# One fused attention and feed-forward layer on eight cores: two kinds of loads on another queue, two PSUM copies on ScalarE, and four staging buffers in place of two

## The chip, the cores and the metric

The kernel runs on one Trainium2 chip, on all 8 of its cores. Each core does the whole layer for one batch element, with weights of its own in its inputs; the cores exchange nothing. Times are device microseconds of the slowest core.

## The reference

Per core: x is 4096 tokens x 1024. It is normalised; from that come a multi-head attention with a low-rank key and value path, and a gated feed-forward whose weights are rounded to three values and whose activations are rounded to 8 bits. Both are added to x.

```python
xn = _layernorm(x, axis=-1)                       # x: (8, 4096, 1024)
# attention: 8 heads of 256, rank 64
q = xn @ Wq.T;  kv = xn @ Wkv_down.T
k = kv @ Wk_up.T;  v = kv @ Wv_up.T
attn = softmax(q k^T / 16);  out = (attn v) @ Wo.T
# feed-forward, inner size 4096
_weight_quant(w): scale = 1 / clip(mean(|w|), 1e-5);  clip(round(w*scale), -1, 1) / scale
_act_quant(x):    scale = 127 / clip(max|x| over the row, 1e-5);  clip(round(x*scale), -128, 127) / scale
ffn = bitlinear(silu(bitlinear(xn, w_gate)) * bitlinear(xn, w_up), w_down)
return x + attention + ffn
```

## The kernel before

The program is a list of operations, each given to one of five engines by `p.add(engine, function, reads, writes)`. Each engine carries out its own operations in the order of the list. Before each, it waits for all earlier operations that wrote what it reads, or that read or wrote what it writes. `emit` turns these into semaphore waits: one counter per engine, and twelve per DMA queue. A wait is left out if the same engine has already waited for that counter at an equal or higher value (`maxw`). A DMA is an operation too: "sync" (SP), "scalar" (ScalarE) and "gpsimd" are its issuing queues, and the issuing engine stands in order with it. All DMAs that write one DRAM tensor, such as `wqT_d` or `xnqT_d`, depend on one another, through that tensor's `Buf`.

There are four stages.

**Preparation.** A loop over 32 tiles of 128 tokens. In each tile, in the order of the list:

- SP loads x into one of two buffers `xst` (L582).
- VectorE sums the row (L585), ScalarE sums its squares (L588); small operations make mean and scale; ScalarE writes the normalised row in bf16 into `p1b` (L608) and in f32 into `xn32` (L612).
- `emit_passA_abs` three times: ScalarE takes the sum of absolute values of a 128 x 1024 piece of a feed-forward weight (L518), with 96 pieces in all.
- `emit_prep_comp` three times, through tile 18: a plane of Wk_up or Wv_up ("up", 32 planes, 16 KB each), of Wq (16 planes, one group of eight transposes) or of Wo (8 planes, two groups of eight) is transposed by TensorE (L354, L367), copied by VectorE (L358, L371), and for Wq and Wo stored by SP from a buffer `stgB` into `wqT_d` or `woT_d` (L374).
- `emit_kv` of the tile before: TensorE L543, VectorE's copy L548 of 64 x 128.
- VectorE takes the row's maximum (L621), TensorE transposes the normalised tile (L630), VectorE copies it into `arA` (L635).
- `emit_xnq_out` of the tile before: TensorE transposes the rounded row (L528), VectorE copies it (L533), SP stores it into `xnqT_d` (L536).
- VectorE rounds the row, five operations (L446 to L458).
- `emit_passA_dma` three times: GpSimd loads the next 512 KB pieces (L507) into three buffers `wstA`; then `emit_prep_dma` three times: GpSimd loads the next planes with a cast to bf16 (L341) into three buffers `lodB`.

From tile 21 on, q, k and v of head 0 are worked out in between (L391, L409, L432), with their evictions shared by VectorE and ScalarE.

**Attention.** For each head, q (L391, 128 matmuls that read `wqst`, two buffers), k and v, then for eight blocks of 512 queries the scores (L742), their exponentials (L747), the product with v (L753), and the eviction with the reciprocal (L768). The output is transposed (L780), copied (L787) and stored by SP (L790). Beside it, the feed-forward weights are rounded, transposed (L806), copied (L815) and stored by GpSimd (L818). The Wq part of the next head is loaded by `emit_wqst` (L381), which stands in the list behind the last block of the head before.

**Feed-forward** up (L929, L935) and down, with the output projection (L1037, L1051), follow.

Of the kernel before, what the change touches and what calls it, by code (L numbers as in the profile page):

```python
# [10 lines left out]
AF = mybir.ActivationFunctionType  # L11
# [7 lines left out]
LR = 64  # L19
# [135 lines left out]
def build_nc(debug=False):  # L155
# [29 lines left out]
    p = Prog()  # L185
    with contextlib.ExitStack() as ctx:
# [3 lines left out]
        arB = sbuf("arB", [128, 38912], BF16)  # L190
# [52 lines left out]
        b_psTh = [Buf(), Buf()]  # L243
# [71 lines left out]
                reads=[b_psTh[0]], writes=[b_wkvT])  # L315

        lodB = [arB[:, 8192 + b * 2048: 8192 + (b + 1) * 2048] for b in (0, 1, 2)]
        stgB = [arB[:, 16384 + b * 1024: 16384 + (b + 1) * 1024] for b in (0, 1)]
        b_ldB = [Buf(), Buf(), Buf()]
        b_stB = [Buf(), Buf()]  # L320
        prep_tiles = []
        for r in range(DO // 128):
            prep_tiles.append(("up", wku_d, wkuT, b_wkuT, r, 0))
# [21 lines left out]
        def emit_prep_comp():  # L345
            if _pc[0] >= _pd[0] or _pc[0] >= len(prep_tiles):
                return
            i = _pc[0]
            _pc[0] += 1
            kind, srct, dst, b_dst, r, cols = prep_tiles[i]  # L350
            par = i % 3
            if kind == "up":
                tb = nb()
                p.add("tensor", lambda e, par=par, tb=tb: e.transpose(  # L354
                    BKap(tb)[0:LR, 0:128], lodB[par][:, 0:LR],
                    ident[:]),
                    reads=[b_ldB[par], b_ident], writes=[b_psTh[tb]])
                p.add("vector", lambda e, r=r, dst=dst, tb=tb: e.tensor_copy(  # L358
                    dst[:, r * 128:(r + 1) * 128],
                    BKap(tb)[0:LR, 0:128]),  # L360
                    reads=[b_psTh[tb]], writes=[b_dst])
                return
            for g in range(cols // 1024):
                tb = nb()
                for dc in range(8):
                    cc = g * 8 + dc
                    p.add("tensor", lambda e, cc=cc, dc=dc, par=par, tb=tb: e.transpose(  # L367
                        BKap(tb)[:, dc * 128:(dc + 1) * 128],
                        lodB[par][:, cc * 128:(cc + 1) * 128], ident[:]),
                        reads=[b_ldB[par], b_ident], writes=[b_psTh[tb]])  # L370
                p.add("vector", lambda e, par=par, tb=tb, g=g: e.tensor_copy(  # L371
                    stgB[(par + g) % 2][:, :], BKap(tb)[:, :]),
                    reads=[b_psTh[tb]], writes=[b_stB[(par + g) % 2]])
                p.add("sync", lambda e, r=r, g=g, dst=dst, par=par: e.dma_start(  # L374
                    out=dst.rearrange("(cc pp) o -> pp cc o", pp=128)[:, g * 8:(g + 1) * 8, r * 128:(r + 1) * 128],
                    in_=stgB[(par + g) % 2][:, :].rearrange("pp (cc t) -> pp cc t", t=128)),
                    reads=[b_stB[(par + g) % 2]], writes=[b_dst], dma=True)

        def emit_wqst(h):
            wb = h % 2  # L380
            p.add("sync", lambda e, h=h, wb=wb: e.dma_start(  # L381
                out=wqst[wb][:, :].rearrange("pp (dc o) -> pp dc o", o=256),
                in_=wqT_d.rearrange("(dc pp) o -> pp dc o", pp=128)[:, :, h * 256:(h + 1) * 256]),
                reads=[b_d["wqT"]], writes=[b_wqst[wb]], dma=True)
# [40 lines left out]

        def emit_vmemset(h):
            p.add("vector", lambda e: e.memset(vA[:, :], 1.0), writes=[b_vA],
                  extra=((b_stB[0].handover() + b_stB[1].handover()) if h == 0 else ()))

        def emit_vchunk(h, tk):  # L430
            g = (1 + tk % 5) if h == 0 else tk % 6
# [68 lines left out]
        def emit_passA_dma():  # L500
            if _pa_d[0] >= len(passA):
                return
            j = _pa_d[0]
            _pa_d[0] += 1
            wsrc, r, cb, slot = passA[j]
            ab = j % 3
            p.add("gpsimd", lambda e, wsrc=wsrc, r=r, cb=cb, ab=ab: e.dma_start(  # L507
                out=wstA[ab][:, :], in_=wsrc[r * 128:(r + 1) * 128, cb * 1024:(cb + 1) * 1024]),
                writes=[b_wstA[ab]], dma=True)

# [11 lines left out]
        def emit_xnq_out(tc2):  # L522
# [4 lines left out]
            for dc in range(NDC):  # L527
# [2 lines left out]
                    p1b[:, bq * 1024 + dc * 128: bq * 1024 + (dc + 1) * 128],  # L530
                    ident[:]),
                    reads=[rq2, b_ident], writes=[b_psTh[tb]])
            p.add("vector", lambda e, bq=bq, tb=tb: e.tensor_copy(  # L533
                p1b[:, (2 + bq) * 1024:(3 + bq) * 1024], BKap(tb)[:, :]),
                reads=[b_psTh[tb]], writes=[rs2])
            p.add("sync", lambda e, tc2=tc2, bq=bq: e.dma_start(  # L536
                out=xnqT_d.rearrange("(dc pp) t -> pp dc t", pp=128)[:, :, tc2 * 128:(tc2 + 1) * 128],
# [3 lines left out]
        def emit_kv(tc2):  # L541
            for dc in range(NDC):
                p.add("tensor", lambda e, dc=dc, tc2=tc2: e.matmul(  # L543
                    bank(0)[0:LR, 0:128], wkvT[:, dc * LR:(dc + 1) * LR],
                    xnT_sl(dc, tc2 * 128, 128),
                    start=(dc == 0), stop=(dc == NDC - 1)),
                    reads=[b_wkvT, b_arA], writes=[b_bank[0]])
            p.add("vector", lambda e, tc2=tc2: e.tensor_copy(  # L548
                kvT[:, tc2 * 128:(tc2 + 1) * 128], bank(0)[0:LR, 0:128]),
                reads=[b_bank[0]], writes=[b_kvT])  # L550

        pre_q = [(oc_, ts__) for ts__ in range(8) for oc_ in range(2)]
# [547 lines left out]
```

## Time and profile before

| | us |
|---|---|
| median of 3 runs | 5726.8 |
| lowest and highest | 5476.2, 5802.5 |
| the profiled execution | 5474.5 |
| its span, slowest core | 5472.9 |
| spans of the eight cores | 5454.2 to 5472.9 |
| preparation, 0 to 690 | 690 |
| attention, 690 to 3384 | 2694 |
| feed-forward up, 3384 to 4797 | 1413 |
| down and projection, 4797 to 5473 | 676 |

The profiled execution is close to the lowest of the three runs, so its durations are read as those of such a run. PE is TensorE, PEld its weight loads, DVE VectorE, ACT ScalarE, POOL GpSimd, SP SyncE; a "q" behind a name is that engine's DMA issue. A number such as L518 is a line of the kernel. Stages are told by what runs in them: L588 is once per token tile in the preparation, and it starts when x has landed.

### The profile page before, as it was taken

The page shows a single profiled execution, that of the slowest core. Times are in us where ns is not written, and L with a number is a line of the kernel's source. Part 1 is how long each engine was busy: PE and PEld are TensorE (multiplying, and loading weights), DVE is VectorE, ACT ScalarE, POOL GpSimd, SP SyncE. Part 2 cuts the span into 40 slices and gives each one's busy share as a digit, 9 for nine tenths or more (in the row PEclk, how much of TensorE's full clock was granted, in tenths as well). Part 3 has the DMA queues.
Part 4 walks back from the last instruction along what each step waited for, and adds up shares of the span by engine and source line. Part 5 has one row for each costly group of instructions (what it writes and reads, how often), then busy time and mean ns, then how long its engine had stood idle before and what let it go on. Part 6 is the DMA issues. An engine that isn't in the chain of part 4 may idle for free.

```text
span 5472.9 us, 91640 instructions; the slowest of 8 cores (5454.2 to 5472.9 us)
## 1 busy us (share of the span) xinstructions
PE 4221.2 (77%) x24244; PEld 2333.3 (43%) x24244; DVE 2068.7 (38%) x2817; ACT 2165.4 (40%) x3587; POOL 669.8 (12%) x613
## 2 busy tenths in 40 slices
PE   1213399897997988979889797588888888189999
PEld 1112155454563645636446364244444444034444
DVE  5536611212112122121221211399999899201111
ACT  3324466463663645636456364233333333000000
POOL 2110000000000000000000000233333333000000
PEclk8555599898997988979989798799999999599999
DMA  5574411011110110101101312111111111355454
GB/s 136 143 157 127 127 34 44 26 44 35 34 43 21 48 36 26 51 15 47 43 23 45 85 44 74 43 39 32 37 40 32 38 39 28 74 158 135 118 133 108
DMA packets 535678, 350.52 MB, mean 64 GB/s; under 512 B 441920, under 2 KB 486976, under 8 KB 535168
## 3 DMA queue, kind: packets, MB, share of 16 engines
q1 hardware_dynamic: 472016, 159.44, 12.5%
q0 software_dynamic: 45648, 143.28, 9.9%
q10 hardware_dynamic: 17504, 41.95, 2.1%
q8 instruction: 204, 3.34, 0.3%
q14 instruction: 306, 2.51, 0.2%
HBM read 244.61 MB, written 109.05 MB: 65 GB/s over the span
## 4 chain that ended last, share of the span: by engine, by line
PE 58%; DVE 21%; DMA 7%; issue 7%; ACT 4%; SPq 1%; DVEq 1%; POOLq 0%; ACTq 0%; POOL 0%
PE psF L753 17%; PE psF L742 16%; PE psF L1051 8%; PE psF L391 4%; DMA arC<-x 4%; PE psF L929 4%; PE psF L1037 3%; DVE rsc L472 3%; PE psF L935 3%; DVE rsc L469 3%; DVE arB L475 2%; DVE t L463 2%; DVE smf L953 2%; DVE rsc L466 2%; ACT arB L768 1%
## 5 line engine op out<-in xcount | busy, mean ns | idle before, releaser
L747 ACT ACTIVATE arB<-psF 128x512 bf16<-128x512 f32 x2048 | 1216.4, 597 | 746.3 <-PE psF L742 528.8
L753 PE MATMUL psF<-arB 128*128 128x257 bf16 x8192 | 1281.3, 278 | 96.8 <-ACT arB L768 89.3
L742 PE MATMUL psF<-arB 128*128 128x512 bf16 x4096 | 1239.6, 390 | 17.4 <-DVE arB L437 17.4
L753 PEld LDWEIGHTS psF<-arB 128*128 128x128 bf16 x8192 | 783.3, 99 | 538.5 <-issue 178.9
L935 PE MATMUL psF<-arB 128*128 128x512 bf16 x2048 | 496.8, 386 | 68.2 <-DMA arB<-wuT_d 68.2
L929 PE MATMUL psF<-arA,arB 128*128 128x512 bf16 x2048 | 535.9, 409 | 14.0 <-DMA arB<-xnqT_d 14.0
L949 POOL TENSOR_TENSOR arC<-arC 128x512 f32<-128x512 f32 x256 | 430.7, 1683 | 827.3 <-ACT arC L946 827.3
L1051 PE MATMUL psF<-arB,arA 128*128 128x512 bf16 x2048 | 452.5, 381 | 71.9 <-DMA arB<-wdT_d 71.8
L762 DVE RECIPROCAL smf<-psF 128x1 f32<-128x1 f32 x256 | 43.1, 168 | 1128.4 <-PE psF L753 1107.1
L941 ACT ACTIVATE arC<-psF,smf 128x512 f32<-128x512 f32 x256 | 176.0, 688 | 718.3 <-PE psF L935 598.8
L742 PEld LDWEIGHTS psF<-arB 128*128 128x128 bf16 x4096 | 408.6, 100 | 108.3 <-issue 28.5
L935 PEld LDWEIGHTS psF<-arB 128*128 128x128 bf16 x2048 | 205.4, 100 | 327.7 <-issue 100.3
L1051 PEld LDWEIGHTS psF<-arB,arA 128*128 128x128 bf16 x2048 | 200.8, 98 | 318.5 <-issue 80.7
L929 PEld LDWEIGHTS psF<-arA,arB 128*128 128x128 bf16 x2048 | 211.8, 104 | 278.6 <-issue 66.7
L1057 ACT ACTIVATE arC<-psF,smf 128x1024 f32<-128x1024 f32 x32 | 35.6, 1114 | 743.7 <-PE psF L1051 743.7
L391 PE MATMUL psF<-arA,arB 128*128 128x512 bf16 x1024 | 251.3, 411 | 73.0 <-DMA arB<-wqT_d 58.5
L472 DVE SCALAR_TENSOR_TENSOR rsc<-rsc 128x1024 bf16<-128x1024 bf16 x128 | 229.9, 1796 | 13.7 <-DVE rsc L469 0.5
L953 DVE TENSOR_REDUCE smf<-arC 128x1 f32<-128x512 f32 x256 | 175.4, 685 | 150.7 <-POOL arC L949 112.2
L1037 PE MATMUL psF<-arA 128*128 128x512 bf16 x768 | 173.8, 383 | 35.9 <-DMA arA<-aoT_d 35.9
L815 DVE COPY p1b<-psT 128x1024 bf16<-128x1024 bf16 x96 | 66.4, 691 | 352.2 <-PE psF L753 331.9
L1062 DVE TENSOR_TENSOR arC<-arC 128x1024 f32<-128x1024 f32 x32 | 39.2, 1225 | 419.2 <-ACT arC L1057 419.2
L391 PEld LDWEIGHTS psF<-arA,arB 128*128 128x128 bf16 x1024 | 105.7, 104 | 215.1 <-issue 114.1
(128 smaller groups left out, 3663.4 us busy)
## 6 DMA issues: line engine op xcount, KB each, us to landing
arC<-Wg POOLq DMA_DIRECT2D x64, 512.0 KB, 5.5
arC<-Wu POOLq DMA_DIRECT2D x64, 512.0 KB, 5.6
arC<-Wd POOLq DMA_DIRECT2D x64, 512.0 KB, 6.0
hqT_d<-p1b SPq DMA_DIRECT2D x32, 1024.0 KB, 6.2
arA<-hqT_d SPq DMA_DIRECT2D x32, 1024.0 KB, 6.9
arC<-x SPq DMA_DIRECT2D x32, 512.0 KB, 8.1
aoT_d<-arB SPq DMA_DIRECT2D x64, 256.0 KB, 2.1
arC<-x ACTq DMA_DIRECT2D x32, 512.0 KB, 6.6
```

Of the source, the lines that this page charges most:

```text
L391: p.add("tensor", lambda e, oc=oc, ts_=ts_, dc=dc, g=g, wb=wb: e.matmul(bank(g), wqst[wb][:, dc * 256 + oc * 128: dc * 256 + (oc + 1) * 12 ...
L472: p.add("vector", lambda e: e.scalar_tensor_tensor(qq32[:, :], ee32[:, :], 0.5, nn32[:, :], op0=ALU.is_gt, op1=ALU.add), reads=[b_ee, b_nn ...
L742: p.add("tensor", lambda e, bi=bi, c=c, g=g, d2=d2: e.matmul(bank(g), kT[:, d2 * T + c * 128: d2 * T + (c + 1) * 128], qT[:, d2 * T + bi * ...
L747: p.add("scalar", lambda e, g=g, c=c: e.activation(pT[c % 3][:, :], bank(g), AF.Exp, bias=0.0, scale=ISCL), reads=[b_bank[g]], writes=[b_p ...
L753: p.add("tensor", lambda e, c=c, sub=sub: e.matmul(pv_ps(sub, 0, 257), pT[c % 3][:, sub * 128:(sub + 1) * 128], vA[:, c * 257:(c + 1) * 25 ...
L929: p.add("tensor", lambda e, isl=isl, dc=dc, gg=gg, bb=bb: e.matmul(bank(gg), xnq_st[bb][:, dc * 128:(dc + 1) * 128], wgqT_sl(dc, isl * 512 ...
L935: p.add("tensor", lambda e, isl=isl, dc=dc, gu=gu, bb=bb: e.matmul(bank(gu), xnq_st[bb][:, dc * 128:(dc + 1) * 128], wuqT_sl(dc, isl * 512 ...
L941: p.add("scalar", lambda e, isl=isl, gu=gu, h32=h32, tc=tc: e.activation(h32[:, isl * 512:(isl + 1) * 512], bank(gu), AF.Identity, scale=s ...
L949: p.add("gpsimd", lambda e, isl=isl, h32=h32: e.tensor_tensor(h32[:, isl * 512:(isl + 1) * 512], sil32[isl % 4][:, :], h32[:, isl * 512:(i ...
L953: p.add("vector", lambda e, isl=isl, h32=h32, bb=bb: e.tensor_reduce(acc32[:, bb * 8 + isl: bb * 8 + isl + 1], h32[:, isl * 512:(isl + 1) ...
L1037: p.add("tensor", lambda e, oc=oc, n_=n_, bb=bb, wbk=wbk: e.matmul(bkk(wbk[n_]), ao_st[bb][:, oc * 128:(oc + 1) * 128], woT_sl(oc, n_ * 51 ...
L1051: p.add("tensor", lambda e, ic=ic, n_=n_, bb=bb, dbk=dbk: e.matmul(bank(dbk[n_]), hq_st[bb][:, ic * 128:(ic + 1) * 128], wdqT_sl(ic, n_ * ...
```

## The change

Four things are changed, all in the preparation and in the heads' starts.

1. The staging buffers `stgB` for transposed planes of Wq and Wo are four in place of two, taken in turn by a counter.
2. The load of the Wq part of heads 1 to 7 is issued from ScalarE's queue in place of SP's. That of head 0 stays.
3. The 96 loads of weight pieces for the abs-sums are issued from ScalarE's queue in place of GpSimd's.
4. The copies out of PSUM in `emit_xnq_out` and `emit_kv` are ScalarE activations in place of VectorE copies.

```diff
-        stgB = [arB[:, 16384 + b * 1024: 16384 + (b + 1) * 1024] for b in (0, 1)]
+        stgB = [arB[:, 16384 + b * 1024: 16384 + (b + 1) * 1024] for b in range(4)]
+        _sg = [0]
         b_ldB = [Buf(), Buf(), Buf()]
-        b_stB = [Buf(), Buf()]
+        b_stB = [Buf(), Buf(), Buf(), Buf()]
@@ emit_prep_comp
-                p.add("vector", lambda e, par=par, tb=tb, g=g: e.tensor_copy(
-                    stgB[(par + g) % 2][:, :], BKap(tb)[:, :]),
-                    reads=[b_psTh[tb]], writes=[b_stB[(par + g) % 2]])
+                sg = _sg[0] % 4
+                _sg[0] += 1
+                p.add("vector", lambda e, sg=sg, tb=tb: e.tensor_copy(
+                    stgB[sg][:, :], BKap(tb)[:, :]),
+                    reads=[b_psTh[tb]], writes=[b_stB[sg]])
@@ emit_wqst
-            p.add("sync", lambda e, h=h, wb=wb: e.dma_start(
+            p.add("scalar" if h > 0 else "sync", lambda e, h=h, wb=wb: e.dma_start(
@@ emit_passA_dma
-            p.add("gpsimd", lambda e, wsrc=wsrc, r=r, cb=cb, ab=ab: e.dma_start(
+            p.add("scalar", lambda e, wsrc=wsrc, r=r, cb=cb, ab=ab: e.dma_start(
@@ emit_xnq_out
-            p.add("vector", lambda e, bq=bq, tb=tb: e.tensor_copy(
-                p1b[:, (2 + bq) * 1024:(3 + bq) * 1024], BKap(tb)[:, :]),
+            p.add("scalar", lambda e, bq=bq, tb=tb: e.activation(
+                p1b[:, (2 + bq) * 1024:(3 + bq) * 1024], BKap(tb)[:, :],
+                AF.Identity, bias=0.0, scale=1.0),
                 reads=[b_psTh[tb]], writes=[rs2])
@@ emit_kv
-            p.add("vector", lambda e, tc2=tc2: e.tensor_copy(
-                kvT[:, tc2 * 128:(tc2 + 1) * 128], bank(0)[0:LR, 0:128]),
+            p.add("scalar", lambda e, tc2=tc2: e.activation(
+                kvT[:, tc2 * 128:(tc2 + 1) * 128], bank(0)[0:LR, 0:128],
+                AF.Identity, bias=0.0, scale=1.0),
                 reads=[b_bank[0]], writes=[b_kvT])
```

The store behind the staging copy reads the same buffer as before (`stgB[sg]`), and the first fill of `vA` now waits for four buffers in place of two.

## Rows read from the trace of the kernel before

**Rows 1.** Busy time of two stages; window, length, engines PE PEld DVE ACT POOL, clock, DMA.

```profile
0.00:690.00 690.00, 186.21 (x1251) 126.16 (x1252) 384.53 (x725) 244.40 (x385) 92.48 (x158) 0.61 0.53 137
690.00:3384.00 2694.00, 2334.66 (x14802) 1417.92 (x14802) 524.27 (x937) 1437.45 (x2529) 138.40 (x190) 0.91 0.14 40
```

**Rows 2.** The chain of waits of the preparation stage, shares by line.

```profile
by line: DMA arC<-x 31.1%; issue 14.9%; DMA woT_d<-arB 7.2%; DVE smf L621 5.3%; DVE smf L585 4.6%; ACT arC L612 3.9%; DVE p1b L533 2.8%; DMA arB<-Wku 1.8%; PE psF L391 1.6%; DVE rsc L452 1.5%; DVE rsc L455 1.4%; DVE arB L371 1.4%; ACT smf L
```

**Rows 3.** Timeline of a late tile; columns: start, length, engine, line, operation, idle before.

```profile
609.39 1.06 ACT L588 ACTIVATE arC<-arC 128x1024 f32<-128x1024 f32 x1 [8.42 <-DMA arC<-x]
616.36 0.53 POOL L507 DMA_DIRECT2D arC<-Wd  x1 [13.91 <-ACT arC L518]
617.50 0.68 DVE L533 COPY p1b<-psT 128x1024 bf16<-128x1024 bf16 x1
618.10 0.19 ACT L518 ACTIVATION_READ_ACCUMULATOR arC<-arC 128x1 f32 x1
618.26 0.36 SPq L536 DMA_DIRECT2D xnqT_d<-p1b  x1
618.91 0.34 SPq L582 DMA_DIRECT2D arC<-x  x1
626.70 1.06 ACT L588 ACTIVATE arC<-arC 128x1024 f32<-128x1024 f32 x1 [8.14 <-DMA arC<-x]
```

**Rows 4.** Landing times of the x loads (first row) and of the L374 stores (second).

```profile
DMA to landing us min/median/max: 3.9/8.1/18.8
...
DMA to landing us min/median/max: 2.5/2.8/17.4
```

**Rows 5.** Busy time in parts of an early and of a late tile; columns as in the first group.

```profile
110.00:120.40 10.40, 0.00 (x0) 0.00 (x0) 5.67 (x7) 0.69 (x3) 3.03 (x5) 0.50 0.98 232
...
609.40:617.40 8.00, 3.04 (x19) 1.90 (x19) 4.48 (x13) 6.26 (x10) 0.53 (x1) 0.64 0.00 0
617.40:626.70 9.30, 1.03 (x8) 0.82 (x8) 7.16 (x9) 1.16 (x4) 1.45 (x2) 0.50 0.81 255
```

**Rows 6.** Timeline, ScalarE: x landed in two early tiles, one behind the other.

```profile
101.77 1.06 ACT L588 ACTIVATE arC<-arC 128x1024 f32<-128x1024 f32 x1 [10.08 <-DMA arC<-x]
...
120.37 1.06 ACT L588 ACTIVATE arC<-arC 128x1024 f32<-128x1024 f32 x1 [9.71 <-DMA arC<-x]
```

**Rows 7.** Timeline, ScalarE: x landed around the Wo tiles.

```profile
344.03 1.06 ACT L588 ACTIVATE arC<-arC 128x1024 f32<-128x1024 f32 x1 [21.15 <-DMA arC<-x]
...
383.05 1.06 ACT L588 ACTIVATE arC<-arC 128x1024 f32<-128x1024 f32 x1 [30.12 <-DMA arC<-x]
...
419.02 1.06 ACT L588 ACTIVATE arC<-arC 128x1024 f32<-128x1024 f32 x1 [26.25 <-DMA arC<-x]
```

**Rows 8.** Waits of the preparation stage: total us, times, longest.

```profile
DVE arB L371 <- DMA woT_d<-arB: 49.1, 5, 19.0
```

**Rows 9.** Timeline of the start of head 2.

```profile
1295.61 0.47 ACT L768 ACTIVATE arB<-psF,smf 128x256 bf16<-128x256 f32 x1
1299.03 0.36 SPq L790 DMA_DIRECT2D aoT_d<-arB  x1
1301.05 1.01 PE L806 MATMUL psT<-identsb,p1b 128*128 128x128 bf16 x8 [0.94 <-DVE p1b L815]
1306.17 0.36 SPq L381 DMA_DIRECT2D arB<-wqT_d  x1
1310.77 11.60 PE L391 MATMUL psF<-arA,arB 128*128 128x512 bf16 x44 [8.71 <-DMA arB<-wqT_d]
```

**Rows 10.** Waits of the attention stage, TensorE's and SP's.

```profile
PE psF L391 <- DMA arB<-wqT_d: 58.5, 7, 10.2
...
SPq L114 <- PE psF L391: 23.6, 123, 0.4
```

**Rows 11.** ScalarE's copies out of PSUM, grouped by line; mean ns behind busy us.

```profile
L889 ACT ACTIVATE p1b<-psT 128x1024 bf16<-128x1024 bf16 x64 | 65.5, 1024 | 17.1 <-PE psT L884 16.9 <-issue 0.2
L440 ACT ACTIVATE arB<-psF 128x256 bf16<-128x256 f32 x112 | 43.4, 387 | 138.7 <-DVE arB L437 138.7
```

## What it was expected to do

> **What bounds the kernel now.** First I split the span by stage [rows 1]. The preparation stage, from the start to 690 us, keeps TensorE busy for 186 us of 690 and the DMA engines for 0.53 of the time; VectorE, the busiest, has 384 us, so no engine is full there. The attention stage to 3384 us has TensorE busy for 2335 of 2694 us; the two feed-forward stages behind it are not touched by the diff. Next the chain of waits of the preparation stage [rows 2]: 31% of it is the load of x (`arC<-x`), 7% the stores of Wo transposed. So each of the 32 token tiles runs one after the other: load x, compute, only then ask for the next x.
>
> One late tile shows why [rows 3]. x has landed at 609.39. ScalarE ends the third abs-sum at 618.29; VectorE's copy of `xnq` transposed (L533) ends at 618.18; SP stores it at 618.26 and only behind that, in its own order, issues the next x load at 618.91. That lands at 626.70: a period of 17.3 us, of which 9.5 are compute and 7.8 the load. The 7.8 is not the load alone, for a load of x has landed in 3.9 us at best [rows 4]; it shares the DMA engines with the three 512 KB loads of weights for the abs-sums (L507) and the 256 KB store. The window from 617.4 on holds all of that traffic, 0.81 of 9.3 us, or 7.5 us of work; from 609.4 to 617.4 the DMA engines are empty [rows 5]. The early tiles, of which there are 11, have a period of 18.6 us [rows 6].
>
> In the tiles with Wo, x lands at 344.03 and the next at 383.05, 39 us later; then come 36 us [rows 7]. SP issues six stores there. Each writes the same DRAM tensor, so by the kernel's own dependences each waits on SP for the landing of the one before. A landing takes 2.8 us in the median but up to 17.4 [rows 4], and VectorE waits 49.1 us in all for a free `stgB` [rows 8].
>
> In attention, at the start of a head, the last eviction ends at 1296.08 and the store of its output is issued at 1299.03, but SP issues the load of Wq for the head only at 1306.17, and TensorE, whose transposes end at 1302.06, starts at 1310.77 [rows 9]. What SP does from 1299.4 to 1306.1 is told by its waits: 123 waits on matmuls of L391, hardly any with something to wait for, 23.6 us in sum [rows 10]. The buffer `wqst` has 128 readers two heads ago, and SP walks their semaphore values one by one, 6.8/128 = 53 ns each. TensorE waits 58.5 us in seven heads for these loads, 10.2 at most [rows 10]. Head 1, whose buffer has no readers yet, gets its load straight away and so has a small share; six heads have nearly all.
>
> **The change part by part.**
>
> *Wq loads of heads 1 to 7 on ScalarE's queue.* They stand behind the evictions L768 of the head before. ScalarE has by then waited for later matmuls than the 128 readers, so `emit` drops these waits. Issue at about 1296.2 instead of 1306.17; with the landing of 4.5 us seen [rows 9] the data is there at 1300.7, before TensorE ends its transposes at 1302.06. It is a prefetch of 10 us per head for 0.4 us of ScalarE, which has nothing to do then. The whole wait goes: -58 us. Late next are those transposes themselves, which wait for VectorE. Bounds: a landing as slow as 8 us gives back 2.6 us per head, so -42; no row gives more than the 58. SP loses its place on the matmul semaphore and must walk it anew before the wgT loads of head 7 (L730). I cost that at nothing: it is 1280 x 53 ns = 68 us, begun at the end of head 6, about 30 us later than now for loads that the stage at 3384 needs; without that cover it would cost these 30.
>
> *Copy of xnq (L533) and of kv (L548) from VectorE to ScalarE.* In ScalarE's order they stand behind the three abs-sums, which end 8.9 us behind the landing of x. The same copy shape takes ScalarE 1.03 us (L889), the small one at most the 0.39 of a larger copy, L440, and I take 0.35 [rows 11]. So it ends at +10.3 in place of +8.8, and the store and then the x load are issued 1.5 us later: +11.0. VectorE loses 1 us that no one waited for.
>
> *Abs-sum loads (L507) from GpSimd's to ScalarE's queue.* Now GpSimd issues each as its buffer comes free: first at 616.36, 2.5 us ahead of x [rows 3]. On ScalarE all three stand behind the xnq copy, about 0.4 us each, as SP's issues take [rows 3], so the burst begins with the store instead of before it. From issue to first traffic it is about 0.8 us (an estimate: GpSimd's first load is issued at 616.36 and the DMA engines are still empty at 617.4, and I take SP and ScalarE as a little quicker [rows 3, 5]), so the burst starts at +11.1; its work of 7.5 us and 0.2 for completion put x at +18.8, against 17.3: +1.5 us per late tile. Bounds: if x is served before the other loads, 11.0 + 3.9 = 14.9, or -2.4; if it keeps its 7.8 and the lost head start comes on top (the first load is issued 2.5 us ahead of x now, 0.6 then: 1.9 us), 11.0 + 7.8 + 1.9 = 20.7, or +3.4. I take +1.5 because x stands on one ring behind a store of 256-byte packets, and in the rows it is last to land. With 12 such periods (tiles 19 to 31): +18, between -29 and +41.
>
> The row shows loads of different queues sharing the engines: x takes 7.8 where 3.9 is possible. The Trainium skill, DMA: Bandwidth & Descriptors, section Issuing engines are not separate DMA queues, says that a change of issuing engine saves only the issue time; by that rule the move itself brings nothing but its new place in time, which is how the sum has it.
>
> *GpSimd is left with the weight loads L341.* They are no longer behind the waits of L507 and go out as soon as their buffer is read. In the 11 early tiles these are small loads that now fall in the empty 8 us; the burst of the early tiles is 0.98 of 10.4 = 10.2 us [rows 5] and shrinks to the 7.5 of the late ones. Their abs-sums end 0.2 us later than in the late tile, so x lands at +11.3 + 7.5 + 0.2 = 19.0 against 18.6: +0.4 each, +4 in all, between -38 (x served first, 11.2 + 3.9 = 15.1) and +26 (the 3.4 of the late tiles less 1 for the small loads that are gone).
>
> *Four stgB.* The serial stores on SP remain, 6 x 2.6 us at least; what goes is VectorE's wait, some 0.9 us before every second pair, and the abs-sum loads no longer fall into the stores' time from the start. I take -6 for each of the two tiles with six stores, -1 for the third, -3 for the five Wq tiles together: -16, between -40 (the whole of the 49.1, less the overlap) and +10 (early Wo loads of 1 MB read each that slow the stores).
>
> Sum: -58 + 18 + 4 - 16 = -52. The profiled execution lasted 5474.5 us (span 5472.9); the prediction is 5422 us. The median of the three runs shown, 5726.8, is 4.6% above it and their lowest is 5476.2; I forecast against the latter.
>
> **The rivals.**
>
> *x is served first.* Then tiles get faster too: -58 - 29 - 38 - 9 = -134, or 5340. For it: 3.9 us is possible. Against it: the store of 1024 short packets stands ahead of x on the same ring, and in the early tiles the burst ends with x. DMA: Bandwidth & Descriptors of the Trainium skill, section Queues, rings and completion order, has each engine take packets of its queues in turn; the rows agree, since a store that lands in 2.8 us took 17.4 beside large loads. That rule speaks for the forecast. Chance 0.10.
>
> *The lost head start costs its upper bound, and the kernel gets slower.* 41 + 26 = +67, with -58 and nothing from the stores: +9, or 5484. The place is the time from the end of the abs-sums to the landing of x. It decides from 58/23 = 2.5 us per tile. For it: x already waits for everything in the burst. Against it: the engines are empty before. Chance 0.13.
>
> *The Wq loads come no earlier.* If the 6.8 us on SP were something other than the walk (fetching code, say), or ScalarE had to walk too, the change would be 18 + 4 - 16 = +6, or 5480. Against it: head 1, without readers, has no such gap, and the count of 123 waits fits. Chance 0.08.
>
> *The forecast itself*: 0.69.
>
> **How the numbers follow.** The range takes the forecast with its bounds and most of the slower cases: 5375 (the forecast with 2 us less in each of the 23 tiles) to 5470 (with 2 us more). It leaves out the case of x first and the top of the slower one. A change of 2% is 109 us, about what a measurement of this kernel can tell from none. Faster by more needs x first: 0.10. Slower by more needs the upper bound with blocked issues on ScalarE besides: 0.03. Same: 0.87.
>
> **What would show it.** In the profile after: TensorE's wait for `wqT_d` near 0 and heads about 8 us shorter; the x load issued 11 us behind the landing of the last, with late periods near 18.8; the two Wo tiles near 33 and 30 us; VectorE's wait for `woT_d` near 10 or less. The prediction is wrong if late periods stay under 17.3 (x served first) or exceed 19.8, or if ScalarE's own issue of L507 takes microseconds, as SP's x load does behind several stores.

## The result and the profile after

| | before | after |
|---|---|---|
| the profiled execution, us | 5474.5 | 5398.5 |
| spans of the eight cores, us | 5454.2 to 5472.9 | 5378.2 to 5397.0 |
| ratio, after to before | | 0.9875, 95% interval 0.9861 to 0.9889 |
| to the first score matmul, median of the eight cores | 691.8 | 681.5 |
| from there to the first feed-forward matmul | 2697.4 | 2629.8 |
| from there to the first matmul of the down projection | 1401.0 | 1403.6 |

The kernel got faster by 1.25%, about 68 us. Some executions of every kernel had a lower granted clock on four or on all eight cores, which is why the medians of all ten (5712.5 and 5411.6) are 5.3% apart; the ratios and stage times here compare the executions without that. The forecast was 52 us less than the profiled 5474.5. Set against the median of 5726.8 the same 5422 would be a fall of 5.3%, of which four fifths would not be the change's doing; that is how not to read it. Attention gave 68 us where 58 were put, the preparation 10 where a loss of 6 was put.

First the start of head 2 after, as a timeline (start, length, engine, line, operation, idle before).

```profile
1281.31 2.17 ACT L775 ACTIVATE arB<-psF,smf 128x256 bf16<-128x256 f32 x4 [1.60 <-DVE smf L769]
1283.02 0.38 ACTq L384 DMA_DIRECT2D arB<-wqT_d  x1
...
1286.46 0.36 SPq L797 DMA_DIRECT2D aoT_d<-arB  x1
...
1288.45 1.01 PE L813 MATMUL psT<-identsb,p1b 128*128 128x128 bf16 x8 [0.94 <-DVE p1b L822]
1289.26 7.11 PE L394 MATMUL psF<-arA,arB 128*128 128x512 bf16 x23
```

The Wq load is issued at 1283.02, while the last evictions still run, and lands 4.0 us later; the q matmuls follow TensorE's transposes without a gap, against a wait of 8.71 us in [rows 9].

What SP did before its load of Wq is shown by its semaphore instructions, all of which have the line L114. In the kernel before, from 1299.4 to 1306.1:

```profile
L114 SPq EVENT_SEMAPHORE  x128: 17/17/17, 1299.4 to 1306.1; - x128
```

The same 128, in 6.7 us, stand before each of the six loads of heads 2 to 7. The row of 123 waits on L391 in [rows 10], which the prediction took for this walk, is another thing. It lies at 3040 to 3075 us, ahead of the wgT loads of head 7, where SP waits for q matmuls of that head while they run; at 1290 to 1320 the same view has no such row. In the kernel after it has shrunk to two:

```profile
SPq L114 <- DVE arB L794: 2402.2, 64, 110.2
SPq L114 <- DMA aoT_d<-arB: 130.7, 62, 2.8
...
SPq L114 <- PE psF L394: 0.6, 2, 0.3
```

For there SP has some 920 waits to go through ahead of the wgT loads, 48.6 us, and comes to those of head 7 when their matmuls are done.

Now a late tile of the kernel after, the counterpart of [rows 3], and under it its busy time by stretch (window, length, busy of PE, PEld, DVE, ACT, POOL, clock, DMA share, GB/s).

```profile
565.99 1.06 ACT L595 ACTIVATE arC<-arC 128x1024 f32<-128x1024 f32 x1 [0.55 <-DMA arC<-x]
...
573.95 0.82 ACTq L512 DMA_DIRECT2D arC<-Wd  x2
574.70 0.19 ACT L523 ACTIVATION_READ_ACCUMULATOR arC<-arC 128x1 f32 x1
574.79 0.26 ACT L554 ACTIVATE arB<-psF 64x128 bf16<-64x128 f32 x1
574.95 1.01 ACT L538 ACTIVATE p1b<-psT 128x1024 bf16<-128x1024 bf16 x1
574.96 0.34 ACTq L512 DMA_DIRECT2D arC<-Wd  x1
...
576.03 0.36 SPq L542 DMA_DIRECT2D xnqT_d<-p1b  x1
576.54 0.73 SPq L589 DMA_DIRECT2D arC<-x  x1
583.70 1.06 ACT L595 ACTIVATE arC<-arC 128x1024 f32<-128x1024 f32 x1 [2.56 <-DMA arC<-x]
```

```profile
566.00:575.00 9.00, 1.87 (x16) 1.63 (x16) 4.79 (x13) 7.26 (x13) 0.00 (x0) 0.51 0.00 0
575.00:583.70 8.70, 1.57 (x10) 1.02 (x10) 5.15 (x6) 1.34 (x4) 0.00 (x0) 0.50 0.87 271
```

Two of the three weight loads (L512) are issued at +8.0 us behind the landing of x, while the third abs-sum (L523) is still being worked on, and the last one at +9.0, as the xnq copy (L538) starts. The x load is issued at +10.55 and lands 7.2 us later. The DMA work of the burst, 0.87 of 8.7 us, or 7.6 us, is what [rows 5] had. In the mean of the twelve late tiles, all cores, x is issued at +10.8 and lands 7.5 us later, where it was +9.8 and 8.0 before: asked for 1.0 us later, it arrives 0.5 us later.

The same by groups of tiles, medians over the eight cores, in us from the start of ScalarE's sum of squares in one tile to that in another. In most tiles this is the landing of x; where x comes early, the sum starts later than x lands. The columns stand for tiles 0 to 2, then 2 to 11, 11 to 16 with the Wq planes, 16 to 19 with the Wo planes, and 19 to 31. Rows of the experiments are there too and are used below.

| kernel | to tile 2 | 2 to 11 | 11 to 16 | 16 to 19 | 19 to 31 | tile 31 at |
|---|---|---|---|---|---|---|
| before | 43.5 | 169.5 | 127.4 | 98.2 | 222.6 | 662.6 |
| after | 46.3 | 166.5 | 118.8 | 92.2 | 226.5 | 652.4 |
| wq_alone | 43.4 | 169.7 | 127.6 | 96.8 | 222.9 | 661.1 |
| absload_alone | 47.2 | 165.0 | 118.8 | 94.9 | 222.7 | 648.3 |
| four_stgb_alone | 44.1 | 168.3 | 125.7 | 90.2 | 221.8 | 652.6 |
| copies_back | 47.0 | 165.8 | 121.6 | 90.3 | 222.9 | 646.4 |
| x_ahead_same_time | 46.0 | 156.1 | 114.1 | 92.8 | 222.7 | 629.1 |
| x_prefetched | 37.6 | 134.6 | 115.2 | 90.2 | 219.1 | 595.2 |
| store_behind_x | 37.8 | 132.3 | 109.0 | 91.4 | 207.4 | 576.0 |
| prep_rearranged | 38.0 | 133.2 | 119.4 | 87.0 | 205.7 | 582.7 |

Kernels with the same preparation differ in a column by up to 3 us in the medians and at tile 31 by up to 5.4 (the changed kernel 652.4, wq_back_on_sp 654.1, heads_overlapped 657.8), and the cores of one kernel by 12 to 30 at tile 31. A difference of 6 us at tile 31 is therefore hardly more than that.

### The profile page after: what moved, and what is told of

It is laid out like the page before. It is cut to its first block, busy times and chain, and to the rows that moved or that the text cites. A ratio compares the mean times of both kernels' runs of the same rounds, so it can differ in the third digit from the quotient of the medians.

```text
span 5397.0 us, 91583 instructions; the slowest of 8 cores (5378.2 to 5397.0 us)
## 1 busy us (share of the span) xinstructions
PE 4206.8 (78%) x24244; PEld 2328.8 (43%) x24244; DVE 2047.0 (38%) x2753; ACT 2200.1 (41%) x3651; POOL 604.6 (11%) x517
## 4 chain that ended last, share of the span: by engine, by line
PE 59%; DVE 20%; DMA 7%; issue 7%; ACT 5%; SPq 1%; DVEq 1%; ACTq 0%; POOLq 0%; POOL 0%
PE psF L760 17%; PE psF L749 16%; PE psF L1058 8%; PE psF L394 4%; DMA arC<-x 4%; PE psF L936 3%; PE psF L1044 3%; DVE rsc L477 3%; PE psF L942 3%; DVE rsc L474 3%; DVE arB L480 2%; DVE t L468 2%; DVE smf L960 2%; ACT arB L775 2%; DVE rsc L471 2%
## 5 line engine op out<-in xcount | busy, mean ns | idle before, releaser
L749 PE MATMUL psF<-arB 128*128 128x512 bf16 x4096 | 1234.8, 389 | 17.4 <-DVE arB L442 17.4
L936 PE MATMUL psF<-arA,arB 128*128 128x512 bf16 x2048 | 536.4, 409 | 7.3 <-DMA arB<-xnqT_d 7.3
L936 PEld LDWEIGHTS psF<-arA,arB 128*128 128x128 bf16 x2048 | 211.8, 104 | 271.6 <-issue 59.4
L474 DVE SCALAR_TENSOR_TENSOR rsc<-arC,smf,rsc 128x1024 bf16<-128x1024 f32 x128 | 189.9, 1484 | 15.3 <-DVE rsc L471 0.9
```

The source lines that it names most:

```text
L474: p.add("vector", lambda e: e.scalar_tensor_tensor(ee32[:, :], src_ap, sx, nn32[:, :], op0=ALU.mult, op1=ALU.subtract), reads=b_srcs + [b_ ...
L749: p.add("tensor", lambda e, bi=bi, c=c, g=g, d2=d2: e.matmul(bank(g), kT[:, d2 * T + c * 128: d2 * T + (c + 1) * 128], qT[:, d2 * T + bi * ...
L936: p.add("tensor", lambda e, isl=isl, dc=dc, gg=gg, bb=bb: e.matmul(bank(gg), xnq_st[bb][:, dc * 128:(dc + 1) * 128], wgqT_sl(dc, isl * 512 ...
```

## Experiments on the heads' starts

### wq_back_on_sp: the change without its second part

```diff
-            p.add("scalar" if h > 0 else "sync", lambda e, h=h, wb=wb: e.dma_start(
+            p.add("sync", lambda e, h=h, wb=wb: e.dma_start(
```

> The changed kernel with the Wq loads of heads 1 to 7 back on SP's queue. Theory (walk): SP goes through 128 waits before each of the loads of heads 2 to 7, so the time from the last product with v (L760) to the first matmul of q (L394) goes back from 8.8 us to about 18 us per head (10.7 for head 1), 121 us in seven heads in place of 62, and the attention stage is about 60 us longer; the whole is near 5470. Rival (the prefetch matters little and the gain of attention came from the order of the preparation stage or from TensorE's clock): the attention stage stays within 15 us of the changed kernel, the whole near 5415.

Ratio to before 0.9997 (0.9984 to 1.0010): the whole gain is gone. Attention takes 2695.9 us, and TensorE waits again:

```profile
PE psF L394 <- DMA arB<-wqT_d: 59.5, 7, 9.7
```

From the last product with v to the first q matmul it is 118 to 123 us in seven heads, against 62 to 65 after and 119 to 123 before (lowest and highest of the eight cores). The changed kernel's other three parts still shorten its preparation, to 683.8, but in the time of the whole that cannot be told from nothing.

### wq_alone: only the second part

```diff
-            p.add("sync", lambda e, h=h, wb=wb: e.dma_start(
+            p.add("scalar" if h > 0 else "sync", lambda e, h=h, wb=wb: e.dma_start(
```

> The kernel before with only the Wq loads of heads 1 to 7 moved to ScalarE's queue. Theory: the whole gain of attention and none of the preparation: 5475 - 60 = 5415, ratio 0.989; preparation unchanged at about 692 us to the first score matmul. Rival (the parts depend on one another): less than 40 us.

Ratio 0.9869 (0.9850 to 0.9888), four runs within 5394.9 to 5406.0: the one line gives all that the change gives, as far as the intervals tell (some 10 us to either side, which is all that the preparation gained). Attention takes 2629.3 us, the preparation 690.1.

### wq_sp_short_walk: the same queue, one wait for 128

In `emit`, for the Wq loads only, the dependences are first reduced to the highest value of each semaphore:

```diff
-                for d in op["deps"]:
-                    w(ekey[d], val[d])
+                if op["fold"]:
+                    top = {}
+                    for d in op["deps"]:
+                        top[ekey[d]] = max(top.get(ekey[d], 0), val[d])
+                    for k_, v_ in top.items():
+                        w(k_, v_)
+                else: ...
```

> The kernel before, Wq loads still on SP, but for these eight DMAs only the highest value of each semaphore is waited for, so 128 waits become one. Theory (walk): SP issues each load about 0.5 us behind the store of the last block's output, as head 1 does now, and the time from the last L753 to the first L391 is about 10.7 us in all heads, 75 in sum against 121: a gain of 45 us, 5430. Rival (SP is held by something else, such as fetching its instructions): the time stays near 18 us per head and the whole near 5475.

```profile
1296.57 0.36 SPq L798 DMA_DIRECT2D aoT_d<-arB  x1
...
1297.02 0.41 SPq L389 DMA_DIRECT2D arB<-wqT_d  x1
...
1301.70 8.61 PE L399 MATMUL psF<-arA,arB 128*128 128x512 bf16 x30 [2.10 <-DMA arB<-wqT_d]
```

SP issues the load 0.45 us behind the store, where it took 7.1 before [rows 9]. The start of a head takes about 11 us, 77 in sum (75 forecast), attention 2654.7: 43 of the 68 us come back without any change of queue. The whole took 5432.9 and 5433.4 us, 5430 forecast. The rest is the place ahead of the store, that is ahead of the transposes and the copy that the store waits for; 2.10 us of waiting are left above. So the mechanism is the walk, and two thirds of the gain are the program's own waits that nobody needed. SP's waits for head 7's q matmuls, ahead of the wgT loads, are here as in the kernel before (119 of them, 22.2 us), which shows again that they had no part in the heads' starts.

## Experiments on the preparation

### absload_alone and four_stgb_alone

The kernel before with, in the first, the L507 loads on ScalarE's queue, and in the second, four buffers for the planes.

```diff
-            p.add("gpsimd", lambda e, wsrc=wsrc, r=r, cb=cb, ab=ab: e.dma_start(
+            p.add("scalar", lambda e, wsrc=wsrc, r=r, cb=cb, ab=ab: e.dma_start(
```

> The kernel before with only the 96 abs-sum loads (L507) moved to ScalarE's queue. Theory (the abs-sum loads now leave in one burst about 8 us behind the landing of x, not strung out from 7 us on, and GpSimd's plane loads go out in the time when the DMA engines are empty): preparation 8 to 15 us shorter than the 691.8 us of before, most of it in the early tiles and the Wq and Wo tiles. Rival (the queue of a load is of no effect): within 4 us of 691.8. Attention as before, 2697 us.

> The kernel before with only the four staging buffers. Theory (SP issues the stores one after the other, each behind the landing of the last, so the buffers only take away VectorE's short copy between two stores): preparation 3 to 8 us shorter than 691.8, all of it in the Wo tiles. Rival (VectorE's wait of 49 us for these stores was on the path): 30 us or more.

Of absload_alone only the preparation is used, for in its lowest time, 5742.3 us, cores 4 to 7 had a granted clock of 0.81 to 0.82. It reaches tile 31 at 648.3, 14 us sooner than before: 4.5 in tiles 2 to 11, 8.6 in the Wq tiles, 3.3 in the Wo tiles, nothing in the late ones, less 3.7 at the start. That is the forecast's upper end, and where it was forecast: those are the tiles in which GpSimd's plane loads no longer stand behind the L507 loads. The four buffers bring 8.0 in the Wo tiles and 10 in all, where 3 to 8 were forecast. VectorE's wait for these stores is all but gone:

```profile
DVE arB L374 <- DMA woT_d<-arB: 4.7, 1, 4.7
```

49.1 us of waiting [rows 8] were worth 8 to 10. The two parts do not quite add: 14 + 10 less 6 for the copies (below) is 18, and the changed kernel has 10. With differences of some us between like kernels I don't read more out of that.

### copies_back: the change without its fourth part

```diff
-            p.add("scalar", lambda e, bq=bq, tb=tb: e.activation(
-                p1b[...], BKap(tb)[:, :], AF.Identity, bias=0.0, scale=1.0),
+            p.add("vector", lambda e, bq=bq, tb=tb: e.tensor_copy(
+                p1b[...], BKap(tb)[:, :]),
```

(and so for kv).

> The changed kernel with the copies of xnq and kv back on VectorE. Theory (the tile's end is set by the burst of loads, which starts with the abs-sum loads that ScalarE's queue issues about 8 us behind the landing of x, and x is the last of it): x is issued 1.3 us earlier but lands no more than 0.3 us earlier; preparation within 10 us of the changed kernel's 681 us. Rival (x's own issue sets its landing): 1.3 us per tile less, 23 tiles or more, preparation 30 to 40 us shorter and the whole near 5375. Attention unchanged under both.

```profile
563.63 0.82 ACTq L512 DMA_DIRECT2D arC<-Wd  x2
564.71 0.36 SPq L541 DMA_DIRECT2D xnqT_d<-p1b  x1
564.82 0.34 ACTq L512 DMA_DIRECT2D arC<-Wd  x1
565.32 0.37 SPq L587 DMA_DIRECT2D arC<-x  x1
572.87 1.06 ACT L593 ACTIVATE arC<-arC 128x1024 f32<-128x1024 f32 x1 [1.84 <-DMA arC<-x]
```

In this tile x is asked for at +9.3 us instead of +10.55, and lands 7.55 us later instead of 7.2; over the late tiles of all cores it is 1.0 us sooner. The preparation is 6 us shorter (646.4 at tile 31; 675.0 against 681.5 to the first score matmul), 3.6 of them in the twelve late periods, 0.3 us each. The 6 are hardly more than kernels with the same preparation differ by; the late periods are firmer, for the kernels with both moves have 226.5 to 227.3 there and copies_back has 222.9. So the move of the copies delays x's issue by 1.0 us per tile and the next tile by 0.3, because x ends a burst whose start it doesn't set. The whole kernel's ratio is 0.9848 (0.9820 to 0.9877), a little better than the change's 0.9875, and the two intervals overlap.

### x_prefetched, store_behind_x and x_ahead_same_time

Three ways to take the x load from behind the store. The first asks for x two tiles ahead, as soon as its buffer is read:

```diff
                 reads=[b_xst[bb], b_st[2], b_st[3]], writes=[b_xn])
+            if tc + 2 < NTC:
+                x_load(tc + 2)
```

> The changed kernel with the load of x for tile t+2 issued as soon as the last reader of its buffer in tile t is done, ahead of SP's stores. Theory (each tile waits for a load that is asked for too late): x is there in time, and the next bound is VectorE's order, whose last rounding operation ends 14.4 us behind the landing of x: periods near 15 in place of 18.5, preparation near 590 us in place of 681, the whole near 5315. Rival (the DMA engines or HBM bound the tile): periods stay above 17.5 and the gain is under 30 us.

The second leaves x where it is in the list and puts the store of xnq of the tile before behind it:

```diff
+            while _late:          # the store of xnq, held from the tile before
+                _late.pop(0)()
             p.add("vector", lambda e, bb=bb, st=st: e.reduce_sum(
```

> The changed kernel with the store of xnq transposed issued behind the next x load on SP, not ahead of it. Theory (on one ring x waits for the store's 1024 short packets, which take turns with the large packets of the abs-sum loads): x lands 4.5 to 5 us behind its issue instead of 7.8, and is issued 0.6 us sooner; periods near 15.5, preparation 50 to 70 us shorter than 681. Rival (the burst is bound by its bytes, whatever the order): less than 15 us.

The third is the second with x held back until the copy of xnq is done, so that only the order of the two is new:

```diff
-                writes=[b_xst[bb]], dma=True)
+                writes=[b_xst[bb]], extra=(_cp[0],), dma=True)
```

> The changed kernel with the x load ahead of the store of xnq on SP, but still held back until ScalarE's copy of xnq is done, so that x is asked for at the old time and only its place before the store is new. Theory (on one ring x waits for the 1024 short packets of the store): x lands 4.5 to 5.5 us behind its issue in place of 7, late periods near 16.5, preparation about 45 us shorter than the changed kernel's. Rival (what helped in the run with the store behind x was only that x was asked for earlier): less than 15 us.

x_prefetched reaches tile 31 at 595.2, 57 us sooner than after; its lowest runs are 5356.2 and 5359.3, against 5398.5 to 5412.8 for the changed kernel. Its early periods are 15.0, as expected from VectorE's order; the whole missed its forecast of 5315. store_behind_x does better, 76 us, one run of 5346.0. What was written as its expectation missed what the edit does: with the store out of the way, nothing on SP holds x back, so it is a prefetch as well. x_ahead_same_time is the clean one, and there the expectation of x landing in 4.5 to 5.5 us fell. For tiles 60 to 200 us into the run and for the late ones, on one core, the median landing of x goes from 7.4 and 7.9 us (after) to 7.0 and 6.9; the first row is that of the late ones. The second is that of x_prefetched, 60 to 200 us, where x is issued 2.5 us ahead of the three 512 KB loads of its tile and the DMA engines are nearly idle:

```profile
arC<-x SPq DMA_DIRECT2D x11, 512.0 KB, 6.9
...
arC<-x SPq DMA_DIRECT2D x9, 512.0 KB, 3.9
```

In x_ahead_same_time tile 31 is reached 23 us sooner, between the two theories; x is also issued 0.3 to 0.5 us sooner, for SP no longer issues the store first. x on its own needs 3.9 us; with the three 512 KB loads ahead of it or beside it on another queue it needs about 7, whether the store is before or behind it. So the store on x's queue costs 0.4 to 1 us, the other loads about 3. In the late tiles the period falls by 0.3 us only (222.7 against 226.5 for twelve). In six of them, here as in the kernel before, x has landed well ahead of its sum (0.9 to 2 us here): the evictions of head 0's q, k and v, which stand ahead of the sums in ScalarE's and VectorE's order, are the later there.

## Experiments beyond the change

### prep_rearranged, short_waits_on_change

prep_rearranged is store_behind_x with the copies on VectorE again, and with the reduction of waits from above for every operation. short_waits_on_change is the changed kernel with that reduction and nothing else:

```diff
-                for d in op["deps"]:
-                    assert val[d] > 0, (i, d)
-                    w(ekey[d], val[d])
+                top = {}
+                for d in op["deps"]:
+                    assert val[d] > 0, (i, d)
+                    top[ekey[d]] = max(top.get(ekey[d], 0), val[d])
+                for k_, v_ in top.items():
+                    w(k_, v_)
```

> The changed kernel with three things: the store of xnq behind the next x load, the copies of xnq and kv back on VectorE, and for every operation only one wait per semaphore (its highest value). Theory (with x in time, VectorE's order bounds the tile, and the copies there cost 1 us each tile): copies back now lose what they gained, preparation 5 to 20 us longer than the 609 of store_behind_x, or the same if the shorter waits pay; the whole 5340 to 5360. Rival (ScalarE's copy is on the path as before): 6 us shorter, 5335.

> The changed kernel with only one wait per semaphore for every operation, nothing else. Theory (walks of many satisfied waits ahead of the loads of the feed-forward weights are what TensorE waits for at that stage's start, 72.7 us for wuT_d): feed-forward up near 1305 us in place of 1403, preparation and attention within 10 us, the whole near 5310. Rival (the 98 us came from the rearranged preparation, which shares nothing with that stage but its DMAs): feed-forward up stays at 1403 and the whole at 5405.

prep_rearranged has its lowest run at 5245.3, 95 us under its forecast of 5340 to 5360, and neither theory had said why: its preparation (616.9 to the first score matmul) is as forecast, but the stage of the feed-forward up takes 1305.2 us in place of 1403.6. short_waits_on_change tells it apart: ratio 0.9688 (0.9665 to 0.9712), with that stage at 1301.3 and the preparation unchanged at 682.5. TensorE's waits in the stage, first after, then here:

```profile
PE psF L942 <- DMA arB<-wuT_d: 72.7, 1, 72.7
```

```profile
PE psF L945 <- DMA arB<-wuT_d: 6.4, 2, 4.3
```

And SP's issues of these loads, first after, then here:

```profile
3311.08 0.98 SPq L910 DMA_DIRECT2D arB<-xnqT_d  x2
3393.89 5.26 SPq L869 DMA_DIRECT2D arB<-wuT_d  x4
```

```profile
3329.33 1.09 SPq L913 DMA_DIRECT2D arB<-xnqT_d  x2
3331.14 22.05 SPq L872 DMA_DIRECT2D arB<-wuT_d  x4
```

The first of SP's loads of wuT goes out 1.8 us behind the one before it, where SP took 82.8, and this is what it did in them:

```profile
L114 SPq EVENT_SEMAPHORE  x1556: 17/17/17, 3312.1 to 3393.5; - x195
```

That is 1556 waits at 52 ns. It is the same walk, over all readers of q, k, v and their buffers, in a stage that the diff doesn't touch and that I had passed over as full. The rest of the 102 us of this stage is at its end, where the time from the last L936 to the first matmul of the down projection goes from 150.8 to 110.5 on the slowest core.

The attention stage is 17 us longer with short waits (2646.8), where at most 10 were expected. The sum of TensorE's waits hardly changes in it; what changes is its granted clock, which takes two levels, 2.4 and 1.2 GHz. The table has the time at the lower one, medians over the eight cores in us. The score loops are the eight stretches from a head's first score matmul to its last.

| kernel | attention | at 1.2 GHz | score loops | at 1.2 GHz |
|---|---|---|---|---|
| before | 2697.4 | 501 | 2062.0 | 130.9 |
| after | 2629.8 | 432 | 2055.7 | 116.6 |
| wq_alone | 2629.3 | 433 | 2056.2 | 118.0 |
| wq_sp_short_walk | 2654.7 | 457 | 2060.6 | 128.0 |
| short_waits_on_change | 2646.8 | 466 | 2080.9 | 155.2 |
| all_together_again | 2582.6 | 392 | 2075.0 | 144.7 |

With short waits the score loops are 25 us longer, and 39 us more of them run at the lower level, which at half the speed is 19 of the 25. What lies between the last score matmul and the feed-forward is 9 us shorter. Why the clock is lower in these loops no run shows.

### heads_overlapped, all_together and all_together_again

The Wq load is issued at the fifth of eight blocks of the head before, and the transposes of a head's last block are placed between the q groups of the next head.

```diff
+                        if oc * 8 + ts_ >= 3:
+                            for _ in range(4):
+                                if held:
+                                    held.pop(0)()
...
+                if bi == 4 and h < NH - 1:
+                    emit_wqst(h + 1)
...
-            for fn in trans_tasks(7):
-                fn()
+            held = list(trans_tasks(7))
```

all_together and all_together_again are one and the same kernel, this with prep_rearranged.

> The changed kernel with the Wq load issued half a head earlier and the transposes of a head's last block placed between the first groups of q of the next head. Theory (the 8.8 us from the last product with v to the first q matmul are TensorE waiting for ScalarE and VectorE in its own transposes, and q has no need to stand behind them): at most 1 us is left, 55 us less in seven heads, and up to 10 us more where TensorE's clock does not fall; the whole near 5350. Rival (q's first group waits for something else, a bank or the eviction): less than 30 us.

> prep_rearranged and heads_overlapped in one kernel. If the parts add: 5405 - 65 - 57 = 5283, ratio to before 0.965. If the early Wq load meets other loads or the stages shift the cost: 5300 to 5340.

> The kernel all_together once more, for more runs of it, since its profile fell in a disturbed run. If the parts add: 5245 - 55 = 5190, ratio to before 0.948. If the denser start of the heads takes TensorE's clock down: the attention stage no shorter than the 2630 us of the changed kernel in undisturbed cores, and the whole above 5240.

The times of heads_overlapped (5523.1 the lowest, at granted clocks of 0.84 to 0.86 against 0.87 to 0.88 after) say nothing of the whole; its two quickest cores have an attention stage of 2578.3 us against 2629.8, 51 less where 55 were forecast. all_together reached 5188.3 once, under both of its forecasts (5283, or 5300 to 5340), which knew nothing of the 102 us of the feed-forward stage; its profile is not used. That of all_together_again is of its fastest execution: 5175.8 us, attention 2582.6 us on all cores within 2 us, feed-forward up 1305.7, preparation 612.9 to the first score matmul. At a head's start the transposes now run between q matmuls:

```profile
1220.10 0.39 PE L802 MATMUL psT<-identsb,arB 128*128 128x128 bf16 x4
1220.33 1.89 PE L397 MATMUL psF<-arA,arB 128*128 128x512 bf16 x8
1222.05 0.39 PE L802 MATMUL psT<-identsb,arB 128*128 128x128 bf16 x4
1222.28 1.89 PE L397 MATMUL psF<-arA,arB 128*128 128x512 bf16 x8
```

The forecast was 5190. Attention is 64 us shorter than with the same waits and without the overlap (2646.8), 9.1 us per head start. This is the fastest kernel of the study: 5175.8 and, in the first batch, 5188.3, against 5475 before and 5398.5 to 5412.8 for the change. No interval can be given for it.

## Why the prediction was right or wrong, point by point

The forecast of 5422 us was 24 too high, and most of it in the preparation, which was to lose 6 us and gained 10. The step that failed is the place in time of the abs-sum loads on ScalarE's queue; it put +18 and +4 us into the sum for the late and the early tiles, and the runs showed +4 and -3. The term for attention was right in kind and 10 us too small.

**The Wq loads: the mechanism right, the size 10 us short.** The waits of 58.5 us are gone to the last (-58 put). The starts of seven heads went from 121 to 62 us, the median of the cores. The q, k and v matmuls behind them take 2 to 3 us less, which the prediction refused to count. With wq_alone the stage is shorter by 68 as well, so the other 6 or 7 belong to this part too. The table above places them in the score loops: these are 6.3 us shorter, and 14 us less of them run at 1.2 GHz, worth 7. It is so in every kernel with the old load (128 to 134 us at the lower level in before, wq_back_on_sp, four_stgb_alone and wq_sp_short_walk) and with the new one (109 to 118 in after, wq_alone and copies_back); how the load's place acts on the clock is open.

That SP is held by a walk, at 53 ns a wait, was right (wq_sp_short_walk), but the row given for it was misread: the 123 waits of 23.6 us are those of head 7 ahead of wgT, about 0.2 us each, and that 123 is near 128 is luck. The walk itself is in the trace as 128 semaphore instructions before each of six loads. That the walks elsewhere cost nothing was right for the one the change itself makes, before wgT (920 waits and 48.6 us, where 1280 and 68 were put, done 290 us before the feed-forward starts); it was never asked of those already there, and those were worth more than the change.

**The abs-sum loads: wrong in sign for the early tiles, and the step that failed is their place.** "On ScalarE all three stand behind the xnq copy" took the order of the list for the time of issue. ScalarE's queue issues DMAs while its engine still works: two of the three went out 2.3 us before the time put, before the third abs-sum was done. So the burst starts at about +9 and not at +11.1, and the late period grew by 0.3 us and not by 1.5 (3.9 in twelve periods against 18). In tiles 2 to 11 it fell by 0.3 where +0.4 was put, and the first two tiles lost 2.8. absload_alone says that alone this part is a gain of 14. The sign that was named, late periods near 18.8, came true by luck: they are 18.9 in the mean, but they were 18.6 before, and the 17.3 of [rows 3] that the forecast started from is a short one.

**The copies: the direction right, its size and worth not.** x is asked for 1.0 us later, 1.5 put, and that costs 0.3 us per late tile (copies_back). I had added that delay and the delay of the burst as one; only the second counts, and it did not take place.

**The rival of x served first** was weighed on a false ground. I wrote that x is slow because it stands behind short packets on its ring. x_ahead_same_time took these away, and x still needed 7 us. In x_prefetched, ahead of the large loads of the other queue, it needed 3.9; so it is they that slow it. The share of the store in x's time, which I had from one landing of 17.4 us, was put too large.

**Four buffers and the Wo tiles: the sum right, the parts by luck.** -16 was put for Wq and Wo tiles together, and -14.6 was measured. But of the 13 put for the Wo tiles 6.0 came, and of the 3 put for the Wq tiles 8.6, which absload_alone has without the buffers: they are the abs-sum loads' doing. The two long Wo periods went from 38.7 and 36.1 to 36.2 and 32.8 us, 33 and 30 put, and VectorE still waits 13.8 us for these stores, 10 put. The prediction's reason, that SP issues the stores one behind the other so that VectorE's 49 us of waiting are worth little, stands (8 to 10 us in four_stgb_alone).

**The rivals with a slower end** did not come. The lost head start never reached 2.5 us per tile; in the late tiles it was 0.3, and the first two lost 2.8 together.

**The queue rule of the Trainium skill** (DMA: Bandwidth & Descriptors, section Issuing engines are not separate DMA queues), that a change of the issuing engine saves only issue time, is borne out for the traffic: the burst's work is 7.6 us after and 7.5 before. The 68 us are of the issue's side: an issuing engine stands in an order with waits of its own, and ScalarE's had less to walk and less to wait for than SP's (128 waits before each load of heads 2 to 7).

## What to carry to other kernels

Where an engine's DMA is issued microseconds behind the last thing that it can depend on, count the semaphore instructions between them in the profile, in that window and not over the stage: at 53 ns each here, a buffer with a hundred readers costs a stall, and one wait for the highest value does the same. Look for it at every stage's start, for the largest one here was in the stage that the change didn't touch. A load that is asked for at a tile's end is worth moving in the list before anything is made faster around it: 57 to 76 us here, against 10 for the three edits of the change in the same tiles.

## What the runs showed of the hardware that I had not expected

ScalarE's DMA issues run ahead of its own activations: L512 is issued at 573.95, while the third abs-sum runs until 574.80 and ahead of the kv and xnq copies (574.79 and 574.95) that precede it in the list. A satisfied semaphore wait costs SP 52 to 53 ns (6.8 us for 128, 81.4 for 1556). A 512 KB load needs 3.9 us alone and about 7 beside three others of its size, whether these are issued by GpSimd (7.8 in the late tiles before) or by ScalarE (7.9 after). Score loops with the same matmuls took 2055.7 to 2080.9 us with 116.6 to 155.2 us of them at the lower clock.
